# A selective scan with a mixture of experts: the last chunk's states summed in two ways

**Profiler page.** One profiled execution on the slowest core, in us unless ns is written; L12 is line 12 of the kernel. 1 busy time (PEld: TensorE's weight loads), 2 busy tenths in 40 slices (PEclk: granted clock), 3 DMA queues, 4 the chain that ended last, 5 costly groups with the idle time before them and its releaser, 6 DMA issues.

```text
span 512.8 us, 7071 instructions
## 1 busy us (share of the span) xinstructions
PE 451.0 (88%) x2186; PEld 272.0 (53%) x2186; DVE 442.1 (86%) x610; ACT 406.6 (79%) x702; POOL 442.3 (86%) x259
## 2 busy tenths in 40 slices
PE   7748895889899898999899899999899898789996
PEld 2325554664565545564466645664565545544443
DVE  1395979998999979998999979998999889998971
ACT  4796978998789977998889978998789976657511
POOL 2683999999998999989999999999998989979410
PEclk9977998999999999999999999999999999889999
DMA  7241325433244323624246324634254342432201
GB/s 185 87 144 42 108 83 148 139 104 109 72 139 139 109 80 106 201 92 113 79 117 186 107 82 103 205 96 116 80 131 141 109 107 99 123 104 82 82 20 42
DMA packets 45731, 56.57 MB, mean 110 GB/s; under 512 B 8574, under 2 KB 22142, under 8 KB 45694
## 3 DMA queue, kind: packets, MB, share of 16 engines
q1 hardware_dynamic: 44048, 56.08, 37.5%
q10 hardware_dynamic: 1550, 0.05, 0.2%
q0 software_dynamic: 96, 0.00, 0.0%
HBM read 53.49 MB, written 2.62 MB: 109 GB/s over the span
## 4 chain that ended last, share of the span: by engine, by line
PE 30%; DVE 30%; ACT 23%; issue 14%; ACTq 1%; DVEq 1%
DVE h_ring L883 25%; ACT decay_ps L649 7%; PE job_ps L1051 5%; PE job_ps L1043 4%; PE job_ps L1041 4%; PE y_ps L1149 4%; ACT bx_t L671 3%; PE y_ps L1108 3%; PE decay_ps L1119 3%; DVE hid L846 2%; ACT xn L545 2%; PE job_ps L995 2%; ACT L739 2%; ACT du L682 1%; PE y_ps L1157 1%
## 5 line engine op out<-in xcount | busy, mean ns | idle before, releaser
L510 POOL TENSOR_TENSOR hc<-h_ring,c_sb 128x1024 f32<-128x1024 f32 x126 | 295.6, 2365 | 18.8 <-DVE h_ring L883 11.8
L649 ACT ACTIVATE decay_ps<-dt,a_neg 128x512 f32<-128x512 f32 x194 | 131.3, 685 | 45.1 <-DVE h_ring L883 44.6
L500 POOL TENSOR_TENSOR bx_pool<-dtu,b_sb 128x1024 f32<-128x1024 f32 x53 | 125.5, 2368 | 0.0
L1108 PE MATMUL y_ps<-ident,hc 128*128 128x128 f32 x896 | 116.3, 276 | 1.9 <-POOL hc L510 1.9
L1108 PEld LDWEIGHTS y_ps<-ident,hc 128*128 128x128 f32 x896 | 104.4, 143 | 24.6 <-issue 14.8
L883 DVE TENSOR_TENSOR_SCAN h_ring<-decay_ps,carry,bx_pool 128x512 f32<-128x512 f32 x78 | 95.6, 1266 | 2.4 <-ACT decay_ps L649 1.9
L883 DVE TENSOR_TENSOR_SCAN h_ring<-decay_ps,carry,bx_dve 128x512 f32<-128x512 f32 x68 | 83.6, 1262 | 0.0
L1119 PE MATMUL decay_ps<-ident,bx_t 128*128 128x128 f32 x248 | 38.8, 286 | 22.3 <-DVE h_ring L883 22.2
L883 DVE TENSOR_TENSOR_SCAN h_ring<-decay_sb,carry,decay_ps 128x512 f32<-128x512 f32 x46 | 56.0, 1259 | 0.6 <-PE decay_ps L1119 0.6
L860 DVE TENSOR_TENSOR bx_dve<-b_ps,dtu 128x1024 f32<-128x1024 f32 x44 | 52.8, 1200 | 3.6 <-PE b_ps L1101 3.6
L671 ACT ACTIVATE bx_t<-dtu_t,b_t 128x256 f32<-128x256 f32 x124 | 52.5, 494 | 0.0
(11 more groups left out here) (116 smaller groups left out, 611.3 us busy)
## 6 DMA issues: line engine op xcount, KB each, us to landing
c_sb<-bc_rows SPq DMA_DIRECT2D x128, 256.0 KB, 3.4
b_sb<-bc_rows SPq DMA_DIRECT2D x53, 256.0 KB, 3.6
x_t<-in_L_attn_x_dram SPq DMA_DIRECT2D x8, 256.0 KB, 4.5
x_res<-in_L_attn_x_dram SPq DMA_DIRECT2D x8, 256.0 KB, 2.8
out_dram<-out_sb SPq DMA_DIRECT2D x8, 256.0 KB, 5.2
w<-in_L_ffn_routed_w_dram SPq DMA_DIRECT2D x3, 256.0 KB, 4.0
bc_rows<-bc_sb SPq DMA_DIRECT2D x8, 64.0 KB, 1.6
w_in<-in_L_attn_W_in_dram SPq DMA_DIRECT2D x1, 256.0 KB, 3.3
```

The lines of the kernel that those rows point to most:

```text
L500: pool.tensor_tensor(bx_pool[:, i % BX_POOL_RING], dtu[:, c % 2], b_sb[:, i % B_RING].unsqueeze(1).to_broadcast([P, KD, CHUNK]), ALU.mult) ...
L510: pool.tensor_tensor(hc[:, g % Y_RING], h_ring[:, :, g % H_RING], c_sb[:, g % C_RING].unsqueeze(1).to_broadcast([P, KD, CHUNK]), ALU.mult) ...
L649: nc.scalar.activation(decay_s[:, k], dt[:, c % 2, k], ACT.Exp, scale=a_neg[:, k, s:s + 1]).then_inc(s_decay, 1)
L1108: ins = mm(y_ps[:, t // 2, at:at + P], src[:, k, t * P:(t + 1) * P], ident[:], start=first and t % 2 == 0 and k == 0, stop=last and t % 2 ...
```

**Timings so far.**

| | us |
|---|---|
| median of 3 runs | 515.4 (515.4 to 515.65) |
| profiled execution | 514.73 |
| its span | 512.8 |
| PE busy | 451.0 (88%) |
| DVE busy | 442.1 (86%) |
| POOL busy | 442.3 (86%) |
| ACT busy | 406.6 (79%) |

**Task.**

```python
def step(h, inp):                       # per token, h is (batch, 256, 16)
    u_t, dt_t, B_t, C_t = inp
    dA = jnp.exp(dt_t[..., None] * A)
    h = h * dA + (dt_t * u_t)[..., None] * B_t[:, None, :]
    y_t = jnp.einsum('bds,bs->bd', h, C_t) + D_param * u_t
    return (h, y_t)
...
y = y * _silu(z)
return y @ W_out + b_out
...
routed_out = jnp.einsum('etd,te->td', routed, gates)
shared_out = jax.vmap(_expert, in_axes=(None, 0, 0, 0))(xf, shared_w1, shared_w3, shared_w2).sum(axis=0)
...
x = x + attn(xn) + ffn(xn)
```

**Modification.** In the last chunk the first twelve states and the skip term are now summed by tokens as in the other chunks. ScalarE reads this sum, TensorE turns it back into `y_ps`, and the last four states are added to it with the identity. The diagonal matrix is gone. State 13's product with C moves from VectorE to GpSimd, and its input from GpSimd to the way by tokens. The tables of slots are new throughout; in the last chunk the experts' up projections and their SiLU stand earlier (`last_up` 2384 in place of 2449).

```diff
-POOL_B_LAST = [1, 5, 9, 13]
-TOKEN_B_LAST = [3, 7, 11]
-DVE_C_LAST = [13, 15]
+POOL_B_LAST = [1, 5, 9]
+TOKEN_B_LAST = [3, 7, 11, 13]
+DVE_C_LAST = [15]
+TURNED_LAST = 12
...
-WHEN_LAST = {"A0": 686, "A1": 706, "A2": 748, "A3": 750, "A4": 752, "M0": 713, "M1": 752, "G0": 750, "M2": 762, "G1":
-             778, "G2": 844, "M3": 784, "G3": 871, "M4": 831, "hid0": 730, "hid1": 735, "gated0": 732, "hid2": 766,
-             "gated1": 797, "gated2": 842, "hid3": 790, "gated3": 854, "hid4": 848, "O0": 1170, "O1": 1176, "O2":
-             1179, "O3": 1182, "O4": 1185, "OS": 1188, "rows": 1194, "P0": 1197, "out": 1200, "send": 1191,
-             "residual": 1116}
+WHEN_LAST = {"read_y": 1022, "back": 825, "A0": 642, "A1": 680, "A2": 689, "A3": 691, "A4": 693, "M0": 669, "M1": 694,
+             "G0": 697, "M2": 702, "G1": 748, "G2": 814, "M3": 795, "G3": 818, "M4": 823, "hid0": 675, "hid1": 689,
+             "gated0": 682, "hid2": 760, "gated1": 764, "gated2": 828, "hid3": 792, "gated3": 860, "hid4": 843, "O0":
+             1164, "O1": 1167, "O2": 1170, "O3": 1176, "O4": 1179, "OS": 1182, "rows": 1173, "P0": 1185, "out": 1188,
+             "send": 1182, "residual": 680}
...
 def turned(c):
-    return c < CHUNKS - 1
+    return STATES if c < CHUNKS - 1 else TURNED_LAST
...
             def read_y(c):
-                act.wait_ge(s_sum, STATES * (c + 1))
+                act.wait_ge(s_sum, STATES * c + turned(c))
                 nc.scalar.copy(yz[:], y_ps[:]).then_inc(s_yread, 1)
...
             def add_skip(c):
-                if turned(c):
-                    pe.wait_ge(s_skip, KD * (c + 1))
-                    turn_tokens(du, True, False)
-                else:
-                    pe.wait_ge(s_diag, KD)
-                    for k in range(KD):
-                        mm(y_ps[:, k], d_diag[:, k], u[:, k], start=True, stop=False)
+                pe.wait_ge(s_skip, KD * (c + 1))
+                turn_tokens(du, True, False)
...
             def sum_states(c, s):
-                if turned(c):
-                    ins = turn_tokens(hc[:, g % Y_RING], False, s == STATES - 1)
+                if s < turned(c):
+                    ins = turn_tokens(hc[:, g % Y_RING], False, s == turned(c) - 1)
                 else:
                     for k in range(KD):
-                        ins = mm(y_ps[:, k], ident[:], hc[:, g % Y_RING, k], start=False, stop=(s == STATES - 1))
+                        ins = mm(y_ps[:, k], ident[:], hc[:, g % Y_RING, k], start=False, stop=False,
+                                 skip_group_check=True)
                 ins.then_inc(s_sum, 1)
...
             def turn_back(c):
                 for k in range(KD):
                     for t in range(NT):
-                        ins = nc.tensor.transpose(y_ps[:, k, t * P:(t + 1) * P], y_t[:, t, k * P:(k + 1) * P], ident[:])
+                        ins = mm(y_ps[:, k, t * P:(t + 1) * P], y_t[:, t, k * P:(k + 1) * P], ident[:],
+                                 start=(t == 0), stop=(t == NT - 1 and c < CHUNKS - 1), is_transpose=True,
+                                 skip_group_check=True)
                 ins.then_inc(s_yback, 1)
```

More of the change, by code:

```diff
@@ L48 @@
 SLOTS = QUARTERS * STATES
-TENSOR = {"T0": 318, "R0": 382, "Z0": 372, "Z1": 373, "Z2": 379, "Z3": 380, "X0": 403, "D0": 490, "D1": 492, "B0":
[3 rows of a table removed]
-BANK = {"T0": 1, "R0": 2, "Z0": 0, "Z1": 1, "Z2": 2, "Z3": 0, "X0": 0, "D0": 1, "D1": 2, "B0": 1, "U0": 1, "U1": 0,
-        "A0": 2, "A1": 1, "A2": 2, "A3": 1, "A4": 2, "M0": 0, "M1": 1, "G0": 0, "M2": 0, "G1": 1, "G2": 1, "M3": 0,
-        "G3": 2, "M4": 0, "O0": 2, "P0": 1}
-BANK_LAST = {"O0": 2, "P0": 2}
-TENSOR_MORE = {"gates_in": 419, "less1": 427, "less2": 434, "skip_sum": 636, "back": 887}
@@ L59 @@
[L59 to L63, removed]
@@ L64 @@
-SYNC = {"load_x": -132, "save_bc": 165, "residual": 586, "send": 1120}
-WHEN = {**TENSOR, **TENSOR_MORE, **VECTOR, **SCALAR, **POOL, **SYNC}
-WHEN_FIRST = {"T0": -249, "R0": -93, "Z0": -184, "Z1": -137, "Z2": 570, "Z3": 607, "X0": -77, "D0": -16, "D1": 38,
[4 rows of a table removed]
[L72 to L75, removed]
@@ L77 @@
-WHEN_BEFORE_LAST = {"O0": 1010, "O1": 1017, "O2": 1019, "O3": 1029, "O4": 1063, "OS": 1114, "rows": 1266, "P0": 1423,
-                    "out": 1420, "send": 1429, "residual": 1084}
-WHEN_LAST = {"A0": 686, "A1": 706, "A2": 748, "A3": 750, "A4": 752, "M0": 713, "M1": 752, "G0": 750, "M2": 762, "G1":
[3 rows of a table removed]
-             "residual": 1116}
-AT_STATE = {"load_b": -13, "load_c": 63, "spread_b": 273, "bx_pool": 349, "bx": 281, "bx_t": 200, "turn_bx": 315,
-            "decay0": 220, "decay1": 229, "scan0": 311, "scan1": 312, "keep": 295, "times_c": 406, "times_c_dve": 317,
+TENSOR = {"T0": 335, "R0": 384, "Z0": 372, "Z1": 377, "Z2": 380, "Z3": 383, "X0": 405, "D0": 490, "D1": 492, "B0":
[3 rows of a table added]
@@ new lines @@
+BANK = {"T0": 1, "R0": 2, "Z0": 0, "Z1": 1, "Z2": 2, "Z3": 0, "X0": 0, "D0": 1, "D1": 2, "B0": 1, "U0": 0, "U1": 1,
+        "A0": 2, "A1": 1, "A2": 2, "A3": 1, "A4": 0, "M0": 0, "M1": 1, "G0": 0, "M2": 0, "G1": 1, "G2": 1, "M3": 0,
+        "G3": 2, "M4": 0, "O0": 2, "P0": 1}
+BANK_LAST = {"O0": 0, "P0": 2}
+TENSOR_MORE = {"gates_in": 424, "less1": 431, "less2": 440, "skip_sum": 639, "back": 891}
+VECTOR = {"stats": 202, "top": 380, "gate1": 388, "dtu0": 471, "dtu1": 473, "hid0": 719, "hid1": 733, "gated0": 728,
+          "hid2": 735, "gated1": 761, "gated2": 859, "hid3": 766, "gated3": 860, "hid4": 847, "yz": 869}
@@ new lines @@
+SCALAR = {"norm": 179, "xnt": 240, "ratio": 307, "silu_xz": 287, "save": 318, "part1": 331, "part2": 343, "part3":
+          344, "soft": 387, "skip": 486, "read_y": 781, "rows": 1021, "out": 1082, "b_t": 460, "u0": 471, "u1": 476}
+POOL = {"rstd": 290, "diff": 472, "gates": 477}
+SYNC = {"load_x": -225, "save_bc": 171, "residual": 730, "send": 1053}
+WHEN = {**TENSOR, **TENSOR_MORE, **VECTOR, **SCALAR, **POOL, **SYNC}
+WHEN_FIRST = {"T0": -230, "R0": -103, "Z0": -215, "Z1": -139, "Z2": 534, "Z3": 588, "X0": 44, "D0": 62, "D1": 107,
[4 rows of a table added]
+              759, "gated3": 957, "hid4": 845, "norm": -241, "xnt": -236, "ratio": -81, "silu_xz": -64, "save": 46,
+              "part1": 249, "part2": 276, "part3": 376, "soft": 207, "skip": 479, "b_t": 367, "u0": 474, "u1": 508,
+              "rstd": -244, "diff": -230, "gates": 5, "save_bc": -21, "less_part": 43, "selectors": 295, "last_up":
+              2384}
@@ new lines @@
+WHEN_BEFORE_LAST = {"O0": 956, "O1": 960, "O2": 970, "O3": 985, "O4": 1005, "OS": 1013, "rows": 942, "P0": 1300,
+                    "out": 1279, "send": 1237, "residual": 598}
+WHEN_LAST = {"read_y": 1022, "back": 825, "A0": 642, "A1": 680, "A2": 689, "A3": 691, "A4": 693, "M0": 669, "M1": 694,
[3 rows of a table added]
+             "send": 1182, "residual": 680}
+AT_STATE = {"load_b": -57, "load_c": 37, "spread_b": 279, "bx_pool": 363, "bx": 279, "bx_t": 199, "turn_bx": 317,
+            "decay0": 216, "decay1": 222, "scan0": 306, "scan1": 309, "keep": 293, "times_c": 425, "times_c_dve": 525,
@@ L212, in mixed_layer_program @@
         d_par = sb("d_par", [P, KD])
-        d_diag = sb("d_diag", [P, KD, P])
         a_log = sb("a_log", [P, KD, STATES])
@@ L292, in mixed_layer_program @@
         s_less = sem("less_part_made")
-        s_diag = sem("d_diag_made")
         s_x = [sem("x_even_loaded"), sem("x_odd_loaded")]
@@ L564, in make_less_part @@
                                          scale=part_mask[:, q:q + 1]).then_inc(s_less, 1)
-            def make_d_diag():
-                act.wait_ge(s_weights, 16 * N_WEIGHTS)
-                for k in range(KD):
-                    nc.scalar.activation(d_diag[:, k], ident[:], ACT.Copy, scale=d_par[:, k:k + 1]).then_inc(s_diag, 1)
             def input_projection(n, m):
@@ L745, in _ @@
                         make_less_part()
-                    if due("diag", turn, slot) is not None:
-                        make_d_diag()
                     if (c := due("part1", turn, slot)) is not None:
@@ L769, in _ @@
                             keep_dtu_tokens(c, j)
-                    if (c := due("skip", turn, slot)) is not None and turned(c):
+                    if (c := due("skip", turn, slot)) is not None:
                         skip_term(c)
-                    if (c := due("read_y", turn, slot)) is not None and turned(c):
+                    if (c := due("read_y", turn, slot)) is not None:
                         read_y(c)
@@ L907, in finish_y @@
                 dve.wait_ge(s_xz, 2 * KD * (c + 1))
-                if turned(c):
+                if c < CHUNKS - 1:
                     dve.wait_ge(s_yback, c + 1)
@@ L1002, in project_scan @@
                 for k in range(KD):
-                    pe.wait_ge(s_yz, c + 1 if turned(c) else c + 1 + k)
+                    pe.wait_ge(s_yz, c + 1 if c < CHUNKS - 1 else c + 1 + k)
```

(5 more changed lines are left out.)

**Predicted.** The prediction took TensorE's gapless chain to set the last chunk's end. Gains of 1.1 (tail), 1.2 (state 13's product) and 1.5 us (waits), less 0.6 us, made 3.2 us; forecast 512.0 us, between 508.0 and 515.5 us.

**Outcome.** Run time went down by 0.5%.

The changed kernel took 512.42 us (median of 20 executions, 511.5 to 517.84) against 515.74 us for the kernel before on the same chip (20 executions, 514.95 to 519.14). The ratio is 0.995, with a 95% interval of 0.9929 to 0.9971: 3.3 us faster. In a second comparison it was 512.84 against 516.35 us, ratio 0.9958 (0.9925 to 0.9991).

A forecast was written before the change was run, and what follows sets the result against it.

The forecast's parts named there:

- TensorE's chain would reach from the skip product to the last sum without a gap: Last chunk, kernel before: TensorE sets the end, at 1.72 us per identity sum, ending 6.5 us after the last scan.
- The last sum would end 5.4 us after the last scan in place of 6.5: Last chunk's tail: read 1.01 us, turn back 1.04 us, four sums of 1.72 us; a gain of 1.1 us.
- the reading of the turned sum waits on ScalarE behind the decay of state 15: Last chunk: ScalarE's reading of the twelve states follows that decay, which ended 3.5 us before the last scan's end.
- The scan would come 2.1 us earlier: VectorE, last chunk: 1.2 us from state 13's product plus 1.5 us of waits, less 0.6 us for its turned input.
- VectorE's listed waits for TensorE: Last chunk: VectorE may lose part of its waits for the experts' matmuls, counted as 1.5 us.
- the turned input of state 13: Last chunk: this input, now made by tokens, costs perhaps 0.6 us.
- TensorE would have some 8.7 us less to do: Last chunk: 8.2 us less for twelve sums, about 2.5 us for the skip product; turning back and eight turns added.
- a turned state saves 0.85 us and not 0.68: TensorE, last chunk: turned form takes 1.04 us instead of 1.72 us per state, 12 x 0.68 = 8.2 us less.
- the skip term saved 1.6 us and not 2.5: TensorE, last chunk: the 3.53 us skip product becomes a ninth turned group, about 2.5 us less.
- A falling clock was the way to a slower kernel: Last chunk: TensorE idles some 5 us, clock falls, 5 to 6 us lost, about 518 us; chance of slower 0.13.
- The moved steps elsewhere would be neutral, within 1.5 us: Reordered steps elsewhere in the kernel: taken as neutral, within 1.5 us.

The follow-up runs named there:

- second trace of the changed kernel: The changed kernel run once more with nothing edited, for a second trace; 512.84 us (10 executions), first scan at 27.70 us.
- the old tables' last chunk: Kernel before with only the last chunk's changes, other chunks' tables old, SiLU block six slots later; 514.14 against 515.0 us, ratio 0.9956.

**Why the prediction was right.**

The main cause: in the last chunk the time hung on TensorE's long list and VectorE's list together, and the change shortened both. Twelve states summed by turning take 0.87 us each in place of 1.72 us, and state 13's product of 1.21 us left VectorE. From VectorE's product with z of the chunk before to the end of the kernel took 63.9 us before and 60.7 us after, and that 3.2 us is nearly all of the 3.3 us by which the median fell (515.74 to 512.42 us). Neither part is enough in the new order of steps: with the sum put back alone the kernel took 517.98 us, with state 13 put back alone 516.9 us, and with both put back 518.78 us. With only the last chunk's changes in the old kernel (and the experts' SiLU block on ScalarE put behind both decays of state 7) it took 0.9956 of the old time.

- *TensorE's chain would reach from the skip product to the last sum without a gap.* In the trace before, TensorE has one listed wait there, of 0.27 us, so it was busy throughout. But from 459.9 to 471.6 us the chain that ended last ran through VectorE and ScalarE; TensorE alone set it only from 471.6 us to the last sum.
- *The last sum would end 5.4 us after the last scan in place of 6.5.* Measured 5.5 us, and what follows the last sum is unchanged (11.7 us), as forecast. The reason given, that the reading of the turned sum waits on ScalarE behind the decay of state 15, is half of it: the reading ended at 489.55 us, and an expert's matmul that stands before the turn back in TensorE's list ended at about the same time, having waited 2.43 us for VectorE to free its bank. Both hold the turn back; by this trace, removing one alone would gain nothing. That was not tried.
- *The scan would come 2.1 us earlier.* Measured 2.2 us (45.7 to 43.5). The product of state 13, 1.21 us, is gone from VectorE: with state 13 put back alone the scan ended 1.2 us later. VectorE's listed waits for TensorE in the last chunk, up to the last scan, fell from 0.56 + 1.51 + 1.10 us to one of 2.19 us, so 1.0 us where 1.5 was estimated. The 0.6 us taken off for the turned input of state 13 did not appear: no scan waited for it. These two errors cancel, which is luck.
- *TensorE would have some 8.7 us less to do* (8.2 for twelve states, 2.5 for the skip term, about 2 us of turning added). Its busy time over the whole span fell by 10.3 us. Two terms were off in opposite ways: a turned state saves 0.85 us and not 0.68, since the 1.04 us taken for it overlaps what follows (12 x 0.85 = 10.2 us), and the skip term saved 1.6 us and not 2.5, since in its turned form it too ran at the low clock (0.50). That only 3.3 us reached the end is as forecast.
- *A falling clock was the way to a slower kernel.* It did not happen at the end of the changed kernel, where TensorE waited 2.43 us (some 5 us had been allowed for) and its granted clock stayed at 1.00. With state 13 put back it did: 4.44 us of waiting, a granted clock of 0.50 (1.2 GHz) from 490.0 to 495.5 us, and 2.1 us lost, not the 5 to 6 us that the prediction priced, because the clock was back at 1.00 (2.4 GHz) from 497 us. The Trainium skill, page "TensorE: Matmul & The Clock Gate", Part 1, says that idle time throttles TensorE to 1.2 GHz and activity restores 2.4 GHz; these traces agree. The length of one wait does not decide it: at the end of chunk 6 the clock of the changed kernel fell to 0.50 at about 443.2 us, after waits of 0.52, 1.25 and 0.46 us close together.
- *The moved steps elsewhere would be neutral, within 1.5 us.* Outside the last chunk that is borne out: the old order there, with the last chunk's changes, had the same ratio to the kernel before (0.9956, 0.9925 to 0.9986) as the changed kernel (0.995 and 0.9958), but only with the SiLU block six slots later; without that there was no gain (0.9999). In the last chunk itself the moved steps are not neutral: with the sum and state 13 put back they lengthened it by 1.5 us (65.4 against 63.9), and the kernel took 1.006 of the old time. Whether they help once the sums are shorter is not shown; no run had the shorter sums in the old order of the last chunk.

What the prediction did not see is that the two parts need each other; it added them up. Put back one at a time, the turned sums are worth 64.5 - 60.7 = 3.8 us and state 13's new ways 64.0 - 60.7 = 3.3 us, while the whole change is worth 3.2. Each is worth much because the other parts were placed around it: without the turned sums TensorE's backlog holds up VectorE, and without the shorter VectorE list TensorE waits until its clock falls.

Left open: how much of the 0.8 us by which the old tables' last chunk stays longer (61.5 against 60.7 us) hangs on which moved step, and how the turned sums alone would do in the old order of the last chunk.

**What to carry to other kernels.**

An engine that is busy without a gap does its harm where others wait for it: with the longer sums put back, the last scan ended 4.8 us later because VectorE waited with scans and gate products, while the tail behind it was 1.1 us shorter. When an engine is relieved, look next at what it now waits for just before the end, since a wait there can lower TensorE's clock for the work that follows (4.44 us of waiting cost 2.1 us more here). And when steps of one fixed order are moved, check which neighbour they now stand in front of: here six slots decided between no gain and most of it.

**What the runs showed of the hardware.**

The same code had a granted clock of 0.50 from 12 to 18 us in one execution and 1.00 in another, and its first scan 3.4 us later (31.10 against 27.70 us). In the slower execution the warm-up matmuls, which begin at 1.26 us in both, took 5.67 us in place of 6.52, and TensorE then waited 2.41 us in place of 1.56 us for the first normalised rows: the start that ran faster at first was the one that lost its clock. Two traces do not show that the shorter warm-up caused the fall. The page "TensorE: Matmul & The Clock Gate" of the Trainium skill (Part 1) says that the moment of the clock's rise varies from run to run; here it is a fall that came in one execution and not in the other, and it decided some 3 us of one kernel, as much as the change itself.

The clock came back behind turning passes alone. In the second trace of the changed kernel TensorE did nothing but turning passes (`is_transpose`) from 449.87 to 453.34 us; its granted clock was 0.50 all that time and 1.00 from 453.6 us on. In the kernel before, ordinary matmuls stood there from 450.14 us, and the clock was 1.00 from 453.3 us.

The twenty executions of the changed kernel spread over 6.3 us, with a recorded clock of 0.972 to 0.975 in those near 511.7 us and 0.955 to 0.962 in most of those above 515 us.
